# Cross-attention and expert FFN: which engine makes the low halves of the weights and the high halves of the gated activations

**Trace summary.** The page is one execution under the profiler, slowest core; times in us unless marked ns, Lnnn a source line. Parts: engine busy times, 40 slices in busy tenths (PEclk is TensorE's granted clock), DMA queues, the critical chain, the costliest instruction groups (busy, mean ns, idle before and its releaser), DMA issues.

```text
span 1501.4 us, 22519 instructions
## 1 busy us (share of the span) xinstructions
PE 1412.4 (94%) x9046; PEld 786.8 (52%) x9046; DVE 698.8 (47%) x1369; ACT 888.2 (59%) x965; POOL 315.2 (21%) x203
## 2 busy tenths in 40 slices
PE   3888999999999999999999999998999999999996
PEld 2433344434434434444443443325888887778775
DVE  4334234225325314423522531224578987767764
ACT  0475877787787787788878779993211222222220
POOL 0000000000000000000000000020001588888885
PEclk9898999999999999999999999998999999999998
DMA  4573485396287467458639528613443545555543
GB/s 154 168 124 103 109 134 147 109 139 166 97 128 144 134 105 128 144 109 130 152 109 155 135 78 109 136 53 127 140 136 104 182 96 137 137 137 133 135 97 42
DMA packets 101144, 187.73 MB, mean 125 GB/s; under 512 B 17200, under 2 KB 51504, under 8 KB 101040
## 3 DMA queue, kind: packets, MB, share of 16 engines
q1 hardware_dynamic: 84192, 155.06, 44.2%
q0 software_dynamic: 16000, 29.91, 10.6%
q10 hardware_dynamic: 848, 1.31, 0.3%
HBM read 122.24 MB, written 64.00 MB: 124 GB/s over the span
## 4 chain that ended last, share of the span: by engine, by line
PE 76%; POOL 9%; DVE 5%; DMA 4%; issue 3%; ACT 2%; SPq 1%; POOLq 0%; DVEq 0%
PE acc L1170 25%; PE score L1154 17%; PE score L1210 11%; PE misc L1068 6%; PE misc L1081 6%; PE score L1225 4%; POOL gu_lo L532 3%; POOL out L564 3%; POOL d_lo L532 2%; PE misc L1104 2%; PE misc L1089 2%; ACT probs L608 2%; DMA key_scr<-key_parts 1%; PE misc L1113 1%; PE misc L1096 1%
## 5 line engine op out<-in xcount | busy, mean ns | idle before, releaser
L608 ACT ACTIVATE probs<-score 128x1024 f32<-128x1024 f32 (+1 forms) x832 | 780.8, 1048 | 205.8 <-PE score L1154 205.0
L1170 PE MATMUL acc<-probs,values 128*32 128x512 f32 (+1 forms) x3328 | 447.8, 610 | 5.7 <-ACT probs L608 3.1
L1154 PE MATMUL score<-queries,keys 48*128 48x512 f32 (+1 forms) x1664 | 316.8, 454 | 2.7 <-DMA keys<-key_scr 2.7
L617 ACT ACTIVATE gelu<-score 128x512 f32<-128x512 f32 x96 | 57.5, 599 | 346.3 <-PE score L1210 344.1
L1154 PEld LDWEIGHTS score<-queries,keys 48*128 48x128 f32 (+1 forms) x1664 | 127.3, 182 | 255.6 <-ACT probs L608 204.4
L510 POOL DMA_DIRECT2D ctx_raw<-ctx_t x32 | 23.4, 733 | 808.4 <-DVE ctx_lo L682 807.3
L1170 PEld LDWEIGHTS acc<-probs,values 128*32 128x32 f32 (+1 forms) x3328 | 66.4, 108 | 153.0 <-issue 131.4
L688 DVE CAST key_parts<-misc 128x512 fp32r<-128x512 f32 (+1 forms) x64 | 36.8, 576 | 213.2 <-PE misc L1068 198.7
L1210 PE MATMUL score<-tok_hi,gu_hi 128*128 128x512 f32 x384 | 121.4, 398 | 7.9 <-POOL gu_lo L532 7.9
L1210 PE MATMUL score<-tok_lo,gu_hi 128*128 128x512 f32 x384 | 119.7, 393 | 0.0
L1210 PE MATMUL score<-tok_hi,gu_lo 128*128 128x512 f32 x384 | 119.3, 392 | 0.0
(11 more groups left out here) (126 smaller groups left out, 1518.6 us busy)
## 6 DMA issues: line engine op xcount, KB each, us to landing
keys<-key_scr SPq DMA_DIRECT2D x180, 200.2 KB, 10.3
key_scr<-key_parts SPq DMA_DIRECT2D x48, 512.0 KB, 4.4
gu_raw<-w_gu SPq DMA_DIRECT2D x17, 1024.0 KB, 5.6
ctx_raw<-ctx_t POOLq DMA_DIRECT2D x24, 512.0 KB, 4.4
queries<-query_scr SPq DMA_DIRECT2D x180, 64.0 KB, 3.0
d_raw<-w_d SPq DMA_DIRECT2D x17, 512.0 KB, 6.7
query_scr<-query_parts SPq DMA_DIRECT2D x15, 512.0 KB, 2.9
xn<-x SPq DMA_DIRECT2D x8, 512.0 KB, 3.8
```

The source lines that it names most:

```text
L608: act.activation(probs[0:rows, n % RING, 2 * pair:2 * pair + 2, :], score[k % 3][0:rows, :, :], ACT.Sigmoid, scale=SCALE).then_inc(probs_d ...
L1154: mm = pe.matmul(score[k % 3][0:rows, g, :], keys[quarter % KEY_RING][of, pair, P * st:P * st + rows], queries[half][of, e, pair, :], star ...
L1170: mm = pe.matmul(acc[32 * c:32 * (c + 1), :], values[b % 2][0:rows, st, half, c, :], probs[0:rows, n % RING, c, :], start=(st == 0), stop= ...
```

**Old kernel.**

| | before |
|---|---|
| median of 3 runs | 1501.34 us (1501.15 to 1503.25) |
| profiled execution, its own time | 1503.28 us |
| its span | 1501.4 us |
| TensorE matmul busy | 1412.4 us (94%) |
| VectorE busy | 698.8 us (47%) |
| ScalarE busy | 888.2 us (59%) |
| GpSimd busy | 315.2 us (21%) |
| granted TensorE clock, mean | 0.979 of full speed |

**Reference program.**

```python
def _L0_ffn_ref(hidden_states, gate_w, Wg, Wu, Wd, Ws_g, Ws_u, Ws_d):   # (4, 1024, 256) in its own
    b, s, d = hidden_states.shape                                      # inputs; here b=8, s=512, d=256
    e = gate_w.shape[0]                                                # 16 experts
    cap = int(s * F_C / e)                                             # 64 tokens of each batch
    logits = jnp.einsum('bsd,ed->bse', hidden_states, gate_w)
    scores = jax.nn.softmax(logits, axis=-1).transpose(0, 2, 1)
    topk_w, topk_idx = jax.lax.top_k(scores, cap)
    x_tok = jnp.take_along_axis(hidden_states[:, None, :, :], topk_idx[..., None], axis=2)
    g = jnp.einsum('becd,efd->becf', x_tok, Wg)
    u = jnp.einsum('becd,efd->becf', x_tok, Wu)
    h = jax.nn.gelu(g, approximate=False) * u
    eo = jnp.einsum('becf,edf->becd', h, Wd) * topk_w[..., None]
    ...                                                                # eo added to its tokens' rows
    gs = jnp.einsum('bsd,fd->bsf', hidden_states, Ws_g)
    us = jnp.einsum('bsd,fd->bsf', hidden_states, Ws_u)
    shared = jnp.einsum('bsf,df->bsd', jax.nn.gelu(gs, approximate=False) * us, Ws_d)
    return out + shared

x = x + _L0_xattn_ref(_layernorm(x), ctx_1024, ctx_1024, Wq, Wk, Wv, Wo)
x = x + _L0_ffn_ref(_layernorm(x), gate_w, Wg, Wu, Wd, Ws_g, Ws_u, Ws_d)
```

**Patch.** VectorE makes the low halves of the weight sets 1 to 16 (set_lo), in the middle and at the end of a unit; GpSimd keeps that of set 0 alone. ScalarE makes the high halves of the gated activations (hidden_hi), which VectorE made; VectorE waits for them before it makes the low ones, and does both gating products of a half unit ahead of them. GpSimd's list is then gathers and scatters alone, with the gather of expert e + 3 ahead of the scatter of expert e.

```diff
@@ GpSimd
-                pool.wait_ge(set_hi, 2 * s + which + 1)
+                pool.wait_ge(set_hi, which + 1)
...
             gather(0, 0, False)
-            split_lo(0, 1, 1)
             gather(1, 1, False)
-            split_lo(1, 1, 1)
-
+            gather(2, 0, True)
             for e in range(E):
-                par = e % 2
-                if e + 2 <= E:
-                    split_lo(0, par, e + 2)
-                if e + 2 < E:
-                    gather(e + 2, par, True)
-                if e:
-                    add_rows(e - 1, 1 - par)
-                if e + 2 <= E:
-                    split_lo(1, par, e + 2)
-            add_rows(E - 1, 1)
+                if e + 3 < E:
+                    gather(e + 3, (e + 1) % 2, True)
+                add_rows(e, e % 2)
@@ ScalarE
+            def hidden_hi(n, par, quarters):
+                for f in quarters:
+                    act.wait_ge(hidden_done, FT * n + f + 1)
+                    if f == 0:
+                        wait_past(act, d_full, 2 * n - 2)
+                    act.activation(hid_hi[par][:, f, :], hidden[:, f % 2, :], ACT.Copy
+                                   ).then_inc(hid_hi_done, 1)
...
             def expert(e, par, more_sets):
                 n = e + B
                 gelus(n, (0, 1))
+                hidden_hi(n, par, (0, 1))
                 if more_sets:
                     hi_parts(0, par, e + 2, n - 1)
                 gelus(n, (2, 3))
+                hidden_hi(n, par, (2, 3))
                 if more_sets:
                     hi_parts(1, par, e + 2, n - 1)
@@ VectorE, hidden_quarters
                     dve.wait_ge(gelu_done, now)
+                    wait_past(dve, hid_split, now - 2)
 
                     dve.tensor_tensor(hidden[:, f % 2, :], gelu[:, f % 2, :], u_bank[:, f % 2, :],
                                       ALU.mult).then_inc(hidden_done, 1)
-                    dve.wait_ge(hidden_done, now)
-                    if f == 0:
-
-                        wait_past(dve, d_full, 2 * n - 2)
-                    dve.tensor_copy(hid_hi[par][:, f, :], hidden[:, f % 2, :]
-                                    ).then_inc(hid_split, 1)
-                    dve.wait_ge(hid_split, 2 * now - 1)
+                for f in quarters:
+                    dve.wait_ge(hid_hi_done, FT * n + f + 1)
                     dve.tensor_tensor(hid_lo[par][:, f, :], hidden[:, f % 2, :],
                                       hid_hi[par][:, f, :].bitcast(F32), ALU.subtract
                                       ).then_inc(hid_split, 1)
+
+            def set_lo(which, slot, s):
+
+                dve.wait_ge(set_hi, 2 * s + which + 1)
+                raw, hi, lo = ((gu_raw, gu_hi, gu_lo), (d_raw, d_hi, d_lo))[which]
+                flat = "p w k f -> p (w k f)" if which == 0 else "p t d -> p (t d)"
+                dve.tensor_tensor(lo[slot][:].rearrange(flat), raw[slot][:].rearrange(flat),
+                                  hi[slot][:].rearrange(flat).bitcast(F32), ALU.subtract
+                                  ).then_inc(set_split, 1)
@@ VectorE, shared unit n
                 if n == B - 1:
                     tokens(0)
+                    set_lo(0, 1, 1)
                 hidden_quarters(n, par, (2, 3))
+                if n == B - 1:
+                    set_lo(1, 1, 1)
@@ VectorE, expert
                 hidden_quarters(n, par, (0, 1))
                 if more_tokens:
                     tokens(1 - par)
+                    set_lo(0, par, e + 2)
                 if more_rows:
                     rows_of(e + 2, par, True)
...
                     expert_result(e - 1, 1 - par)
                 hidden_quarters(n, par, (2, 3))
+                if more_tokens:
+                    set_lo(1, par, e + 2)
@@ TensorE, down
-                pe.wait_ge(hid_split, 2 * FT * (n + 1))
+                pe.wait_ge(hid_split, FT * (n + 1))
```

More of the change, by code:

```diff
@@ L289, in build @@
         hidden_done = sem("hidden_done")
+        hid_hi_done = sem("hid_hi_done")
         hid_split = sem("hid_split")
@@ L637, in _ @@
                 gelus(n, (0, 1))
+                hidden_hi(n, n % 2, (0, 1))
                 if n == 2:
@@ L645, in _ @@
                 gelus(n, (2, 3))
+                hidden_hi(n, n % 2, (2, 3))
                 if n == B - 1:
```

**Forecast.** The prediction took GpSimd's serial work to pace the experts. Waits of 13.7 + 7.9 = 21.6 us and some 2 us of small gaps should go: 1501.3 - 23.3 = 1478.0 us, 8 in 10 between 1471 and 1488.

**Effect.** Run time went down by 1.7%.

| | before | after |
|---|---|---|
| median | 1502.3 us (1501.15 to 1503.5, 4 runs) | 1477.18 us (1475.16 to 1478.48, 4 runs) |
| profiled execution, its own time | 1503.28 us | 1478.48 us |
| its span | 1501.4 us | 1476.7 us |

The ratio is 0.9832, 95% interval 0.9814 to 0.9849: the change makes the kernel 25 us faster. The forecast was 1478 us.

The account below looks back on a forecast made before the run.

Parts of the forecast that it names:

- The main cause: In the expert stage GpSimd, in fact full at 35.41 us busy of 40, sets the pace, though TensorE has most work.
- The subtractions on VectorE: In each expert VectorE gains subtractions of 2048 and 1024 elements, taking at most 2.8 and 1.4 us.
- the 14 us an expert of the prediction: VectorE's load per expert stays near 14 us, losing 4.0 us of hid_hi casts and gaining the subtractions.
- The casts on ScalarE: Four hid_hi casts of about 0.6 us an expert fit in on ScalarE, busy only 10.37 us in 40.
- The sum of waits: TensorE's waits from 1150 us on should go: 13.7 us for gathered rows plus 7.9 for gu_lo, 21.6 us.
- small gaps: Small gaps of TensorE should go along with its two waits, saving some 2 us more.
- the last unit's longer chain: The longer chain to hid_lo is hidden except in the last unit, where it costs some 0.3 us.
- the tail behind the last product: At the kernel's end, the tail of about 12 us behind the last product stays.
- The rival: VectorE paces experts, subtractions stretching beside GpSimd's descriptors like 998 ns casts: 21 us an expert, 1515 us; slower given 0.08.

**Why the prediction was right, and where its steps missed.**

**The main cause, which it named, holds.** GpSimd, not TensorE, set the pace of the experts, and the 25 us are the time by which its work took longer than TensorE's. In each expert GpSimd worked through one in-order list of four gathers, four scatters and two subtractions of weight halves (gu_lo and d_lo, of 2048 and 1024 elements), 19.88 us long, while TensorE needs 17.54 us. The change takes the subtractions, 7.7 us of the list, off it. The list falls to 13.2 us, as the scatters take 1.1 us more than before, GpSimd idles 4.3 us a unit, and TensorE runs without a gap. From the transposes near 1233 us to those eleven experts later the kernel before took 1450.94 - 1232.60 = 218.3 us, the kernel after 1427.07 - 1234.16 = 192.9 us: 25.4 us of difference, and the spans differ by 24.7 us. With zeros written in GpSimd's list beside the change (the list 19.4 us long again, VectorE's subtraction of 2048 elements at its 2.28 us) the unit was 19.4 us again and the kernel took 1496.25 us against 1477.18 us.

**The subtractions on VectorE: right, a little overpriced.** The prediction allowed at most 2.8 and 1.4 us; they took 2.28 and 1.23 us, 3.5 us an expert. VectorE had the room: it was busy 29.49 us of 40, and the 14 us an expert of the prediction were 12.9 us. On the Trainium skill's page "GPSIMD Engine Reference", section "3.1 Elementwise — side-by-side cycle accounting", a two-input add of 2048 fp32 elements takes GpSimd 4497 ns and VectorE 2293 ns; by that price the move pays on VectorE too, and the traces agree for VectorE (2282 ns), while GpSimd's took 5112 ns here.

**The casts on ScalarE: they fit in, as said, but the prediction didn't say that they gain nothing.** They took 628 ns each against an estimate of 0.6 us. With the low weight halves moved to VectorE alone the kernel took 1475.85 us, within the spread of the whole change; with the casts moved alone it took 1506.66 us, ratio 1.0012 (0.9998 to 1.0026). The gain is all from GpSimd's shorter list.

**The sum of waits was a lower bound.** The prediction added TensorE's recorded waits, 13.7 us for gathered rows and 7.9 us for gu_lo, and some 2 us for small gaps, and came to 23.3 us (the terms give 23.6 us; less the 0.3 us of the last unit's longer chain it is 23.3). By the spans 24.7 us were saved. In the eleven experts compared, the kernel before was 25.4 us slower, and these rows (before, after; the second figure is TensorE's busy time) show where:

```profile
1232.60:1450.94 218.34, 198.60 (x1144) 169.80 (x1145) 156.11 (x255) 57.14 (x67) 193.09 (x111) 1.00 0.58 133
```

```profile
1234.16:1427.07 192.91, 192.91 (x1145) 171.52 (x1144) 144.13 (x231) 80.67 (x110) 122.26 (x88) 1.00 0.62 150
```

The two waits sum to 19.1 us there and other idle time to 0.6 us. The other 5.7 us are no gaps at all in the profile: TensorE was busy 198.60 us before and 192.91 us after for as many products. The some 2 us for small gaps was the term that was too small. The last unit's longer chain cost 0.2 us where 0.3 was said, and the tail behind the last product stayed at 12.5 us.

**The rival (VectorE becomes the pacer, because its subtractions stretch) did not come about, and its mechanism was misread.** The 998 ns casts were not stretched by GpSimd's descriptors. From 1180 to 1480 us, 47 of the 61 took 0.43 to 0.54 us, and the other 14 took 2.5 to 3.7 us: the mean of 998 ns mixed the two. In the kernel before, with GpSimd's gu_lo running from 1299.71 us to 1304.89 us, VectorE's timeline shows

```profile
1302.48 2.71 DVE L887 CAST hid_hi<-hidden 128x512 fp32r<-128x512 f32 x1
1305.22 0.69 DVE L890 TENSOR_TENSOR hid_lo<-hidden,hid_hi 128x512 fp32r<-128x512 f32 x1
```

The cast ended at 1305.19 us, 0.3 us behind gu_lo. With the casts left on VectorE and both subtractions moved off GpSimd, none took more than 0.73 us beside the same gathers and scatters. With d_lo alone moved and gu_lo left on GpSimd, a copy of 128x4 elements stood 5.38 us in the same way. With two useless subtractions put back on GpSimd beside the change, VectorE's gu_lo took 5.71 us and the kernel 1532.88 us. With zeros only written instead, it took 2281 ns. The descriptors of gathers and scatters do not stretch it: in the kernel after gu_lo took 2282 ns. The Trainium skill's page "SBUF — State Buffer", section "Who interferes with whom", says that VectorE and GpSimd share one pair of SBUF ports, that a copy or cast of VectorE in a two-port mode blocks against any GpSimd instruction, whichever is first, and that a VectorE instruction with two SBUF inputs blocks only against a GpSimd instruction that reads SBUF. For GpSimd's subtractions and fills the traces named here agree with that, the row copies beside the zeros included, which took up to 1.39 us. Beside gathers and scatters they show no cast held for a whole GpSimd instruction: the longest took 0.73 us. In the kernel after GpSimd has no elementwise work in the experts, and nothing holds VectorE up for microseconds: gu_lo keeps its 2282 ns and the row copies take 0.16 us.

**Where the margin is.** That a list shorter than TensorE's unit costs nothing does not hold without a condition. The whole change with one useless subtraction of 1024 elements in GpSimd's list, 14.5 us long and so still shorter than the unit, took 1486.14 us and not 1477. In its trace (1484.59 us) one gather came 2.8 us late, was issued as the load of a later expert's weights began, and landed 4.8 us after TensorE wanted it. In the kernel after the last gather of that unit was issued 3.1 us ahead of the load; that is its margin.

What stays open: with the two useless subtractions the kernel was 28 us slower than the kernel before on the same chip, though its list was no longer (19 us). GpSimd idled 3.03 us in each expert for the row copy that stood behind VectorE's held-up gu_lo, so its unit was about 22 us where it was 19.4 us with the zeros, and by these timelines blocking is the larger part. How much the late gathers that meet the load add was not parted. Nor was it tested why a gather that meets the load lands late.

**What to carry to other kernels.**

When the busiest engine has gaps, measure the period of each in-order list against the busiest engine's own unit: the gain of shortening a list ends where it falls under that unit (19.88 us to 17.54 us here). What lies below is slack, but some of it can be needed: with 14.5 us of list one late gather still cost 6.5 us. Add the recorded waits only as a lower bound. Before leaving elementwise work on GpSimd, look at the longest instances of short VectorE instructions, not the mean: a 0.16 us copy that feeds GpSimd's next gather stood 5.4 us beside GpSimd's own subtraction here, and the next gather waited for it.

**What was not expected of the hardware.**

- A VectorE copy of 128x4 elements, 0.16 us in the kernel after, lasted 5.38 us beside a GpSimd subtraction of 2048 elements that began 0.16 us after it (by the profile's start times), and ended with it.
- Lateness of a gather was not paid in proportion. Issued 3.1 us ahead of the load of the weights, it cost nothing. 2.8 us later, it met the load, and TensorE waited 4.8 us. With the list at 19.4 us, 1.9 us over TensorE's unit, TensorE ran two units at full pace (17.54 us), waited up to 4.8 us at once in the third, and took 18.9 to 20.0 us for the fourth, instead of waiting 1.9 us in each.
- Behind such a wait of 4.8 us the granted clock stood at 0.50 (1.2 GHz) for 3 to 7 us, and the unit behind it took 18.9 to 20.0 us instead of 17.54; behind the waits of at most 1.3 us in each expert of the kernel before, the clock from 1300 to 1340 us was 1.00.
